# Blocks of three slots for the value products, and VectorE's sums behind the maxima of a block

## The diff under test

In pairs 0 to 4 the value products are made in blocks of three slots (`WB` 3) and not of two, with eight probability buffers (`NPB` 8, four of them in a tensor on the right side that is free until the last pair), and VectorE adds the three slots of a block one behind the other, after it has taken the maxima of the guests of the slot. Before, it added one slot in each slot. The last pair keeps blocks of two, four buffers and a sum per slot. The product with ones that totals a chunk's sums comes a slot later, in slot 3 of the next chunk, and the steps that hang on it (copy, moves, inverse) follow one slot later. The counts of `added` now go by additions, not by slots.

```diff
--- before.py
+++ after.py
@@ -65,9 +65,30 @@
 
 
 SLOTS = QC * KT
-NPB = 4
+NPB, NPB_LAST = 8, 4
 NSB = 3
-WB = 2
+WB, WB_LAST = 3, 2
+SUM_AT, SUM_AT_LAST = 3, 2
+
+
+def weigh_block(n):
+
+    return WB if n < LAST else WB_LAST
+
+
+def prob_buffer(slot):
+
+    return slot % (NPB if slot < LAST * SLOTS else NPB_LAST)
+
+
+def slot_before(slot):
+
+    return next((x for x in range(slot - 1, -1, -1) if prob_buffer(x) == prob_buffer(slot)), None)
+
+
+def sums(n, m):
+
+    return n * QC * (KT - 1) + m // KT * (KT - 1) + max(m % KT, 1)
 
 
 UNITS = 2 * KT * KG
@@ -118,7 +139,7 @@
         for c in range(QC):
             chunk = n * QC + c - 1
             if chunk >= 0:
-                slots[n][c * KT + 2][1].append(("sum", chunk // QC, chunk % QC))
+                slots[n][c * KT + (SUM_AT if chunk < LAST * QC else SUM_AT_LAST)][1].append(("sum", chunk // QC, chunk % QC))
     for tile, m in TILE_SLOT.items():
         slots[LAST][m][1].append(("tile", LAST, tile))
         slots[LAST][m + 2][1].append(("rows", LAST, tile))
@@ -141,7 +162,7 @@
 FIRST_QUERIES, FIRST_KEYS = (1, 4), [(0, 3), (6, 7), (9, 10)]
 
 
-SUM_SLOTS = [(4, 6, 10, 12, 14)] * LAST + [(3, 3, 3, 3, 3)]
+SUM_SLOTS = [(5, 7, 11, 13, 15)] * LAST + [(4, 4, 4, 4, 4)]
 
 
 READ = {g: sum(kind in ("unit", "turn") for kind, _, _ in ORDER[:i + 1]) for i, g in enumerate(ORDER)}
@@ -156,7 +177,7 @@
 LATE_SLOT = 4
 
 
-INVERT_SLOT = [9] * LAST + [7]
+INVERT_SLOT = [10] * LAST + [8]
 SUM_MOVES = 6
 
 
@@ -1096,7 +1117,7 @@
         ident = shared.ident
         load_q, load_rows, load_max, load_kv = shared.load_q, shared.load_rows, shared.load_max, shared.load_kv
         pe_ones = sb("ones", [P, D])
-        prob = sb("prob", [P, NPB, 2, QMAX])
+        prob = sb("prob", [P, NPB_LAST, 2, QMAX])
         acc = sb("prob_sum", [P, 2, 2, QMAX])
         o = sb("o", [P, 2, QMAX])
         inverse = sb("inverse", [P, QMAX])
@@ -1110,6 +1131,7 @@
         with ExitStack() as early:
             sb = tensor_in(early, "right")
             sb("max_pass", [P, 2 * HALF + 2 * S], F32R)
+            more_prob = sb("prob_more", [P, NPB - NPB_LAST, 2, QMAX])
         qa, ka = shared.qa, shared.ka0
         x1 = tensor_in(keep, "right")("x1", [TT, NTT, CO])
         sb = tensor_in(ctx, "right")
@@ -1172,6 +1194,11 @@
         f_view = rowsD.rearrange("b (t h) r k c -> (b t) (h r k) c", h=TR)
         a_view = aD[0:LAST].rearrange("o p q -> p o q")
 
+        def probabilities(slot):
+
+            buf = prob_buffer(slot)
+            return prob[:, buf] if buf < NPB_LAST else more_prob[:, buf - NPB_LAST]
+
         def tile_bank(tile):
 
             if tile not in END_TILES:
@@ -1477,7 +1504,7 @@
                     if n == 0 and c == 0:
                         pe.wait_ge(ones_set, 1)
 
-                    pe.wait_ge(added, n * SLOTS + (c + 1) * KT)
+                    pe.wait_ge(added, sums(n, (c + 1) * KT - 1))
                     for s in range(2):
                         mm = nc.tensor.matmul(psG[g][s * D:(s + 1) * D, 0, 0:QN[c]], pe_ones[:],
                                               acc[:, (n * QC + c) % 2, s, 0:QN[c]], start=True, stop=True)
@@ -1543,7 +1570,7 @@
                         pe.wait_ge(o_copied, n * QC + c)
                     for s in range(2):
                         mm = nc.tensor.matmul(psO[s * D:(s + 1) * D, 0:QN[c]], v[:, v_tile(t), s * D:(s + 1) * D],
-                                              prob[:, (n * SLOTS + m) % NPB, s, 0:QN[c]], start=t == 0, stop=t == KT - 1)
+                                              probabilities(slot)[:, s, 0:QN[c]], start=t == 0, stop=t == KT - 1)
                     mm.then_inc(weighed, 1)
 
                 def pair(n):
@@ -1579,16 +1606,18 @@
                         for g in after:
                             guest(g)
 
-                        slot = n * SLOTS + m
-                        if slot and slot % WB == 0:
-                            for due in range(slot - WB, slot):
-                                weigh(due)
+                        if m and m % weigh_block(n) == 0:
+                            for due in range(m - weigh_block(n), m):
+                                weigh(n * SLOTS + due)
+                        elif n and m == 0:
+                            for due in range(SLOTS - weigh_block(n - 1), SLOTS):
+                                weigh((n - 1) * SLOTS + due)
 
 
                 pe.wait_ge(shared.hot_set, 2)
                 for n in range(NP):
                     pair(n)
-                for due in range(NP * SLOTS - WB, NP * SLOTS):
+                for due in range(NP * SLOTS - weigh_block(LAST), NP * SLOTS):
                     weigh(due)
                 guest(END[0])
 
@@ -1603,6 +1632,14 @@
 
             @block.scalar
             def _(act):
+                def wait_for_buffer(slot):
+
+                    if slot is None:
+                        return
+                    n, m = slot // SLOTS, slot % SLOTS
+                    act.wait_ge(weighed, slot + 1)
+                    act.wait_ge(added, sums(n, m))
+
                 def copy_out(chunk):
                     n, c = chunk // QC, chunk % QC
 
@@ -1652,17 +1689,15 @@
 
                             act.wait_ge(scores, n * (2 * SLOTS) + 2 * m + s + 1)
                             if s == 0:
-
-                                act.wait_ge(weighed, max(n * SLOTS + m - NPB + 1, 0))
-                                act.wait_ge(added, max(n * SLOTS + m - NPB + 1, 0))
-                            nc.scalar.activation(prob[:, (n * SLOTS + m) % NPB, s, 0:QN[c]], psS[(2 * m + s) % NSB][:, 0:QN[c]],
+                                wait_for_buffer(slot_before(n * SLOTS + m))
+                            nc.scalar.activation(probabilities(n * SLOTS + m)[:, s, 0:QN[c]], psS[(2 * m + s) % NSB][:, 0:QN[c]],
                                                  ACT.Exp).then_inc(exped, 1)
                         if n == LAST and t + KG < KT:
                             for part in range(2):
                                 load_rows(act, n, c, t // KG + 1, t % KG, part, rows_loaded[t % KG])
                         if t == 0 and n * QC + c:
                             copy_out(n * QC + c - 1)
-                        if t == 2 and 0 < n * QC + c <= LAST * QC:
+                        if t == SUM_AT and 0 < n * QC + c <= LAST * QC:
                             copy_sum(n * QC + c - 1)
                         if n < LAST:
                             continue
@@ -1715,21 +1750,21 @@
                 def add(n, m):
 
                     c, t = m // KT, m % KT
-                    chunk, buf = n * QC + c, (n * SLOTS + m) % NPB
+                    chunk = n * QC + c
                     if t == 0:
                         return
-                    sums = acc[:, chunk % 2, :, 0:QN[c]]
+                    total, p = acc[:, chunk % 2, :, 0:QN[c]], probabilities(n * SLOTS + m)[:, :, 0:QN[c]]
                     dve.wait_ge(exped, n * (2 * SLOTS) + 2 * m + 2)
                     if t == 1:
 
                         if chunk >= 2:
                             dve.wait_ge(summed, chunk - 1)
-                        nc.vector.tensor_tensor(sums, prob[:, (buf - 1) % NPB, :, 0:QN[c]], prob[:, buf, :, 0:QN[c]],
-                                                ALU.add).then_inc(added, 2)
+                        first = probabilities(n * SLOTS + m - 1)[:, :, 0:QN[c]]
+                        nc.vector.tensor_tensor(total, first, p, ALU.add).then_inc(added, 1)
                     else:
 
-                        dve.wait_ge(added, n * SLOTS + m)
-                        nc.vector.tensor_tensor(sums, sums, prob[:, buf, :, 0:QN[c]], ALU.add).then_inc(added, 1)
+                        dve.wait_ge(added, sums(n, m) - 1)
+                        nc.vector.tensor_tensor(total, total, p, ALU.add).then_inc(added, 1)
 
                 def invert(chunk):
 
@@ -1791,12 +1826,16 @@
                         for g in before:
                             guest(g)
 
-                        if m >= 1:
+                        if n == LAST and m:
                             add(n, m - 1)
-                        elif n:
-                            add(n - 1, SLOTS - 1)
                         for g in after:
                             guest(g)
+                        if n < LAST and m and m % WB == 0:
+                            for due in range(m - WB, m):
+                                add(n, due)
+                        elif n and m == 0:
+                            for due in range(SLOTS - WB, SLOTS):
+                                add(n - 1, due)
                         if t == INVERT_SLOT[n] and 0 < n * QC + c <= LAST * QC:
                             invert(n * QC + c - 1)
                         if n < LAST:
```

## The computation

```python
x = x + attention(group_norm(x))      # layer 0, 12 heads of 64, 2304 tokens
#   attn = (q * scale) @ k.T + rel_h + rel_w
#   out  = softmax(attn) @ v ; out @ proj_w + proj_b
x = x + fourier_mix(group_norm(x))    # layer 1: rfft2, two block products, irfft2
```

## The kernel as it stood

| what | value |
|---|---|
| time, median of 3 | 1889.74 us (1882.86 to 1904.21) |
| profiled execution | 1904.0 us, span 1901.9 us |
| TensorE matmul busy | 1804.7 us, 95% |
| VectorE busy | 1428.7 us, 75% |
| ScalarE busy | 723.3 us, 38% |
| stretch 640 to 900 us: TensorE, VectorE busy | 256.66 us, 235.67 us of 260, clock 1.00 |
| stretch 1150 to 1400 us: TensorE, VectorE busy | 244.93 us, 218.34 us of 250, clock 0.99 |
| TensorE idle ahead of scores (L1576) | 35.3 us, of which 18.0 for row-logit transfers |

### Its profile

One profiled execution on the slowest core, in us unless ns is written; L12 is line 12 of the kernel. 1 busy time (PEld: TensorE's weight loads), 2 busy tenths in 40 slices (PEclk: granted clock), 3 DMA queues, 4 the chain that ended last, 5 costly groups with the idle time before them and its releaser, 6 DMA issues.

```text
span 1901.9 us, 29352 instructions; the slowest of 8 cores (1875.3 to 1901.9 us)
## 1 busy us (share of the span) xinstructions
PE 1804.7 (95%) x10734; PEld 1249.3 (66%) x10734; DVE 1428.7 (75%) x1720; ACT 723.3 (38%) x1400; POOL 228.0 (12%) x383
## 2 busy tenths in 40 slices
PE   4899999899999999999999999999999999999987
PEld 3788888899855565656555565556565564556657
DVE  6744455398779898999888998999799996666534
ACT  1433331000044444444444444444444445555331
POOL 0000000000001112121211222121211112110000
PEclk9888899999999999999999999999999999999989
DMA  6356777636356637353545446353735336532103
GB/s 191 100 176 188 214 199 209 180 86 151 88 116 136 142 97 175 73 128 97 135 115 123 109 95 160 85 128 88 159 105 115 95 97 161 127 87 61 41 19 115
DMA packets 193781, 236.24 MB, mean 124 GB/s; under 512 B 28935, under 2 KB 180127, under 8 KB 193339
## 3 DMA queue, kind: packets, MB, share of 16 engines
q1 hardware_dynamic: 159921, 187.77, 39.3%
q0 software_dynamic: 15104, 34.48, 7.4%
q10 hardware_dynamic: 18615, 12.12, 2.4%
HBM read 166.00 MB, written 68.27 MB: 123 GB/s over the span
## 4 chain that ended last, share of the span: by engine, by line
PE 62%; DMA 8%; SPq 1%; DVE 1%; issue 1%; ACT 1%; ACTq 0%; DVEq 0%
PE attend_sum L1545 21%; PE attend_s L1576 12%; PE attend_guest L1466 11%; PE attend_s L1577 11%; DMA attend_q_block_last<-row_logits_scratch 4%; DMA space<-row_logits_scratch 3%; PE attend_guest L1500 2%; PE attend_guest L1482 1%; SPq L405 1%; PE mix_ps L1952 1%; PE mix_ps L1982 1%; PE mix_ps L1996 1%; PE mix_ps L2038 1%; PE mix_ps L1983 0%; PE mix_ps L2012 0%
## 5 line engine op out<-in xcount | busy, mean ns | idle before, releaser
L1658 ACT ACTIVATE attend_prob<-attend_s 128x480 f32<-128x480 f32 (+1 forms) x1080 | 540.8, 553 | 635.8 <-PE attend_s L1577 629.5
L1700 DVE TENSOR_REDUCE attend_part_max<-attend_guest 128x1 f32<-128x768 f32 x540 | 508.0, 951 | 108.9 <-PE attend_guest L1466 107.7
L1732 DVE TENSOR_TENSOR attend_prob_sum<-attend_prob_sum,attend_prob 128x960 f32<-128x960 f32 (+1 forms) x480 | 540.9, 1127 | 32.6 <-ACT attend_prob L1658 29.5
L1545 PE MATMUL attend_sum<-attend_prob,space 128*64 128x480 f32 (+1 forms) x2160 | 478.8, 565 | 0.0
L1576 PE MATMUL attend_s<-space 128*128 128x480 f32 (+1 forms) x1080 | 417.9, 387 | 35.3 <-DMA attend_q_block_last<-row_logits_scratch 18.0
L1577 PE MATMUL attend_s<-space 113*128 113x480 f32 x864 | 331.1, 383 | 0.0
L1466 PEld LDWEIGHTS attend_guest<-ka,qa 128*128 128x128 f32 x1080 | 183.4, 189 | 176.5 <-issue 102.9
L1466 PE MATMUL attend_guest<-ka,qa 128*128 128x384 f32 x1080 | 298.0, 363 | 0.3 <-DVE attend_part_max L1700 0.2
L1545 PEld LDWEIGHTS attend_sum<-attend_prob,space 128*64 128x64 f32 x2160 | 134.2, 137 | 220.1 <-issue 137.1
L1576 PEld LDWEIGHTS attend_s<-space 128*128 128x128 f32 x1080 | 205.6, 190 | 106.6 <-issue 38.6
L766 PE MATMUL prepare_product<-space,prepare_w_split 128*128 128x480 f32 (+1 forms) x1008 | 242.5, 401 | 8.2 <-DVE space L971 4.2
(11 more groups left out here) (150 smaller groups left out, 1236.2 us busy)
## 6 DMA issues: line engine op xcount, KB each, us to landing
space<-k_split_scratch SPq DMA_DIRECT2D x108, 192.0 KB, 4.3
space<-row_logits_scratch SPq DMA_DIRECT2D x600, 30.0 KB
space<-q_split_scratch SPq DMA_DIRECT2D x48, 360.0 KB
q_split_scratch<-prepare_qk_split SPq DMA_DIRECT2D x24, 480.0 KB, 3.8
k_split_scratch<-prepare_qk_split SPq DMA_DIRECT2D x48, 240.0 KB, 3.9
space<-q_split_scratch SPq DMA_DIRECT2D x48, 240.0 KB
row_logits_scratch<-prepare_row_split SPq DMA_DIRECT2D x72, 144.0 KB, 3.0
column_logits_scratch<-prepare_column_split SPq DMA_DIRECT2D x36, 288.0 KB, 5.0
```

Source lines behind the costliest of these rows:

```text
L1545: mm = nc.tensor.matmul(psO[s * D:(s + 1) * D, 0:QN[c]], v[:, v_tile(t), s * D:(s + 1) * D], prob[:, (n * SLOTS + m) % NPB, s, 0:QN[c]], s ...
L1658: nc.scalar.activation(prob[:, (n * SLOTS + m) % NPB, s, 0:QN[c]], psS[(2 * m + s) % NSB][:, 0:QN[c]], ACT.Exp).then_inc(exped, 1)
L1700: nc.vector.tensor_reduce(part_max[:, half, t, j:j + 1], psG[g][:, :, 0:HN], mybir.AxisListType.XY, ALU.max).then_inc(guest_read, 1)
L1732: nc.vector.tensor_tensor(sums, sums, prob[:, buf, :, 0:QN[c]], ALU.add).then_inc(added, 1)
```

## Measured

The kernel now needs 1.4% more time.

The kernel after takes 1914.87 us (median), where the kernel before took 1889.74 us; the ratio is 1.0139, 95% interval 1.0106 to 1.0172. It is slower by 1.4%, outside the predicted range of 1858 to 1893 us and on the other side. The chip has now and then a slower state that lasts for a whole execution; medians and ratios here leave such executions out.

What follows compares the result with a forecast made beforehand. In pairs 0 to 4 the prediction took TensorE's order of work as the bound, VectorE close behind. From 1889.7 us it took 14 for blocks and 5 for transfers, added 4 for VectorE: 1875 us, range 1858 to 1893.

Steps and rivals of the forecast that it cites:

- 75 blocks fewer, at 0.19 us each, 14 us: TensorE, pairs 0 to 4: blocks of three make 30 per pair, not 45; each old-size block costs 0.19 us beyond its work.
- Waits for row-logit transfers, 5 us back: TensorE's idle time for row-logit transfers, 18.0 us: each three-slot stretch then holds just one larger block, regaining 5 us.
- VectorE costs 4 us now and then, since the value products cover a burst of sums: Guest banks mostly cover 3.4 us bursts beside 2.64 us value products; slots with two units next to bursts lose 4 us.
- The strongest way to the other side: TensorE waits 0.4 us for a guest bank behind each of 150 blocks, a third unhidden: about 1905 us; slower chance 0.11.

## Review

### Why the prediction was wrong

The kernel was predicted at 1875 us with 11% for slower by over 1%; it took 1914.87 us against 1889.74 us, ratio 1.014. **The main cause: VectorE reads the guests' maxima too late. With three slots between two blocks of value products, and its sums in bursts of three, it falls further behind than the two PSUM buffers of the guests can cover, and TensorE waits for it: 51 us in pairs 0 to 4 by the spacing of its starts, where it was 1.5 us before. That is twice the 25 us that the saved blocks bring.** With each maximum reading only half of its columns (0.55 and not 0.95 us) the kernel after ran at 0.9958 of the kernel before, and the kernel before with the same halving at 0.996: the whole 1.4% is gone.

TensorE's time in pairs 0 to 4 (from the first value product of pair 0 to the first of the last pair, us, mean of the eight cores), split by what each step between two matmul starts has beyond the undisturbed step of its kind, and by the wait that the trace shows there:

| kernel | all | waits for VectorE's maxima | waits for transfers | rest |
|---|---|---|---|---|
| before | 1053.0 | 1.5 | 27.0 | 1024.5 |
| after | 1077.7 | 50.9 | 26.9 | 999.9 |
| after, blocks of three, a sum in each slot | 1076.6 | 48.6 | 28.9 | 999.1 |
| after, blocks of two, sums still in bursts of three | 1131.4 | 84.5 | 20.1 | 1026.9 |
| after, sums in turn into two tensors | 1057.2 | 20.8 | 36.2 | 1000.2 |
| before, halved maxima | 1043.3 | 0.1 | 23.3 | 1019.9 |
| after, halved maxima | 1036.6 | 2.2 | 37.3 | 997.0 |
| the same without later row logits in the short chunk | 1017.1 | 3.0 | 17.4 | 996.8 |

Point by point:

- **75 blocks fewer, at 0.19 us each, 14 us.** The mechanism was right and the size too small. The prediction took the 1.76 us of a block of eight records as eight times 0.22 us, without any cost of its own. The block of twelve takes 2.56 us, so a slot is 0.80 us and each block carries 0.16 us more. With 0.09 us on the way in and 0.09 us behind the first guest it is 0.34 us, and 75 x 0.34 = 25 us. The traces bear it out: TensorE's time outside all waits fell from 1024.5 to 999.9 us. That nothing of it is left is due to VectorE, below.
- **Waits for row-logit transfers, 5 us back.** Wrong. The argument was that each stretch of three slots then holds just one larger block. TensorE's idle time ahead of the scores for these transfers was 18.0 us before and 18.5 us after in the short chunk, 13.8 and 13.1 us elsewhere. Where TensorE waited less for VectorE, it waited more for transfers: 37.3 us with halved maxima, where the kernel before with halved maxima waited 23.3 us. In the short chunk of 384 columns three slots pass fastest; without its later transfers the kernel with halved maxima took 1865.48 us, ratio 0.982 (the kernel before was not run without them). A faster TensorE runs into this load; it does not get away from it.
- **VectorE costs 4 us now and then, since the value products cover a burst of sums.** This is the step that failed, and it decided the sign: it cost 49 us. The forecast compared sums over three slots (6.8 us of VectorE against 6.8 us of TensorE) and trusted two buffers to even them out. Even averages mean that any lag has to be stored, and the store is two buffers. A burst holds VectorE for 3.59 us while the block runs 2.56 us. One wait seen in the timeline cost 0.54 us where its row shows 0.28 us idle, and over the whole execution the idle time ahead of guest matmuls, 24 to 27 us by core, is half of what the starts show as lost.
- **Which part of VectorE's work.** Not the burst alone: with blocks of three and a sum in each slot as before, the kernel took 1919.92 us, ratio 1.017, since guests then come each 1.24 us and a maximum with a sum takes 1.94 us. And not the block alone: with blocks of two and sums in bursts of three it took 1966.67 us, ratio 1.043. In a burst each sum reads what the one before it wrote and starts 1.26 us after it. With the sums in turn into two tensors, as many and as long (the second is left out of the softmax totals), the burst fell to 3.20 us and the kernel to 1898.82 us, ratio 1.0036: waits for VectorE fell by 30 us, those for transfers rose by 9.
- **The strongest way to the other side** was named as TensorE waiting 0.4 us for a guest buffer behind each of 150 blocks, 60 us, of which a third counts. (A third is 20 us, which on 1889.7 us gives 1909.7 and not the 1905 us stated.) That is what happened, two guests behind the block and not right behind it: 51 us, 0.34 us per block. The saved blocks paid for 25 of the 51, half of them and not two thirds. It was given 11%, with TensorE busy 98% and VectorE 89% from 640 to 1400 us in the trace before (744 and 675 of 760 us), which left little room for a lag.

The Trainium skill, Perfetto Trace Analysis, Optimization Strategy, says that the same gap repeated on the engine that should be saturated can mean too few buffers. The trace agrees: 45 waits of the same matmul for the same reader in 760 us. A third buffer for the guests was not tried.

### What to carry to other kernels

When a producer and a reader are nearly equally busy, size a batch by the lag that it makes, not by averages: count what the producer issues in a row between two pauses, what the reader needs for it, and whether the buffers between hold the difference. Here three slots at 1.24 us against 1.94 us did not fit into two buffers, and two slots did. A chain of sums that read each other costs more than its busy time says, 1.26 us a step and not 1.07; two totals in turn take that back. And price a wait by the spacing of the starts, not by the idle time of its row: here the starts showed twice as much.

### What the runs showed of the hardware

- On VectorE a sum of 128x960 that reads the sum just ahead of it starts 1.26 us after it (3.59 us for three, less 1.07 us for the last, halved). A sum that depends on the one before the last starts 1.07 us after its neighbour (1005.84, 1006.90, 1007.97), which is before the 1.15 us shown for that have passed. The wait for the neighbour's result costs 0.19 us. The Trainium skill, VectorE: DVE Perf Modes, The DRAIN you can't avoid, says of eight copies in a row that a semaphore after each costs nothing extra. No run here has such copies; for sums that read each other the wait for the neighbour did cost 0.19 us, and there the measurement decides.
- TensorE's idle time understates a stall: 0.28 us in the row, 0.54 us by the starts; over pairs 0 to 4 of the kernel after, 51 us by the starts against 24 to 27 us of idle time. At the wait of 1008.24 us the guest's weights, too, were loaded only then, after a wait of 0.69 us. That this makes up the rest would explain it; it was not tested.
- Value products for two heads with 64 columns each need 0.80 us per slot of 480 columns, and a block of them 0.34 us on top, in blocks of two and of three alike (75 blocks fewer made TensorE's time outside its waits 24.6 us shorter, 22.9 us with halved maxima).
